# Corner blocks by plain transfers, and the pick for every second tile only

**Profile.** One profiled execution on the slowest core, in us unless ns is written; L12 is line 12 of the kernel. 1 busy time (PEld: TensorE's weight loads), 2 busy tenths in 40 slices (PEclk: granted clock), 3 DMA queues, 4 the chain that ended last, 5 costly groups with the idle time before them and its releaser, 6 DMA issues.

```text
span 2933.2 us, 69824 instructions
## 1 busy us (share of the span) xinstructions
PE 2308.8 (79%) x21314; PEld 1757.2 (60%) x21314; DVE 2023.3 (69%) x3571; ACT 891.6 (30%) x1404; POOL 1685.6 (57%) x1539
## 2 busy tenths in 40 slices
PE   3756597367969896989698969896989698969867
PEld 2433243266657666766676766676667566756746
DVE  6999606644777667766876786678667866696545
ACT  1323004201423332343233324332433243323122
POOL 0000002177767776777677767766777677756772
PEclk9877798677989998999899989998999899989978
DMA  5100120112121212221212221222222212311210
GB/s 113 43 29 29 33 72 0 57 46 49 48 88 46 53 47 91 48 53 45 92 49 51 54 85 46 52 67 65 50 51 81 63 48 52 92 44 41 48 48 18
DMA packets 81316, 160.19 MB, mean 55 GB/s; under 512 B 41663, under 2 KB 46189, under 8 KB 78685
## 3 DMA queue, kind: packets, MB, share of 16 engines
q0 software_dynamic: 49056, 99.65, 13.8%
q1 hardware_dynamic: 22592, 50.90, 4.9%
q10 hardware_dynamic: 9134, 3.81, 0.7%
HBM read 122.80 MB, written 31.46 MB: 53 GB/s over the span
## 4 chain that ended last, share of the span: by engine, by line
PE 56%; DVE 20%; issue 14%; ACT 3%; POOL 3%; POOLq 2%; DMA 1%; DVEq 1%; ACTq 0%; SPq 0%
PE psum L666 15%; PE psum L683 14%; PE psum L560 7%; PE psum L544 5%; PE psum L506 4%; PE psum L647 4%; POOL arena L421 3%; PE psum L531 2%; PE psum L569 2%; PE psum L532 1%; PE psum L525 1%; ACT arena L857 1%; POOLq L433 1%; ACT arena L852 1%; PE psum L636 1%
## 5 line engine op out<-in xcount | busy, mean ns | idle before, releaser
L421 POOL DMA_INDIRECT arena<-corner_table,arena x1519 | 1664.8, 1096 | 719.0 <-issue 569.9
L1342 DVE TENSOR_TENSOR arena<-arena 128x1152 f32<-128x1152 f32 x448 | 582.5, 1354 | 150.6 <-POOLq L406 108.8
L666 PE MATMUL psum<-ident,arena 128*128 128x128 f32 x4608 | 587.0, 283 | 75.8 <-DVE arena L1342 74.4
L683 PE MATMUL psum<-arena 128*128 128x128 f16 x9216 | 545.0, 222 | 61.6 <-issue 53.7
L666 PEld LDWEIGHTS psum<-ident,arena 128*128 128x128 f32 x4608 | 529.0, 147 | 97.8 <-issue 96.9
L683 PEld LDWEIGHTS psum<-arena 128*128 128x128 f16 x9216 | 537.5, 99 | 71.3 <-issue 70.7
L852 ACT ACTIVATE arena<-psum,biasT,w1scale 128x512 f32<-128x512 f32 x512 | 355.3, 781 | 41.5 <-PE psum L544 40.1
L896 ACT ACTIVATE arena<-psum 128x384 f16<-128x384 f32 x192 | 94.1, 490 | 869.9 <-PE psum L636 831.7
L394 POOL MEMSET arena<- 128x16128 f32 x1 | 13.6, 13552 | 477.1 <-DVE scaling L1397 477.1
L560 PE MATMUL psum<-arena,w 128*64 128x512 f32 x1024 | 248.0, 605 | 0.0
L1315 DVE TENSOR_SCALAR arena<-arena,pixel 128x1152 f16<-128x1152 f16 x512 | 225.4, 515 | 3.5 <-ACT arena L896 3.5
(11 more groups left out here) (225 smaller groups left out, 2863.9 us busy)
## 6 DMA issues: line engine op xcount, KB each, us to landing
corner_table<-arena SPq DMA_DIRECT2D x64, 448.0 KB
arena<-corner_table,arena POOLq DMA_INDIRECT x1519
arena<-c_dft SPq DMA_DIRECT2D x16, 1024.0 KB, 4.8
arena<-L_ffn_W ACTq DMA_DIRECT2D x4, 512.0 KB
out_dram<-X SPq DMA_DIRECT2D x8, 256.0 KB
w<-L_ffn_W ACTq DMA_DIRECT2D x2, 512.0 KB
arena<-c_taps SPq DMA_DIRECT2D x1, 392.0 KB
wout<-L_conv_out_w ACTq DMA_DIRECT2D x4, 64.0 KB
```

The lines of the kernel that those rows point to most:

```text
L421: pool.indirect_dma_start(out=ring[:, slot, k, :], out_offset=None, in_=table_rows_of[parity], in_offset=bass.IndirectOffsetOnAxis(ap=ista ...
L666: mm = nc.tensor.matmul(P_TA[g // 4][:, g % 4 * P:(g % 4 + 1) * P], prod[:, slot, k, :], ident[:, :], start=(k == 0), stop=(k == K - 1), i ...
L683: mm = nc.tensor.matmul(P_PICK[p][:, k * P:(k + 1) * P], onehot[:, i, p * PCOLS + k * P:p * PCOLS + (k + 1) * P], tab16[:, part, g, i, :], ...
L1342: V.tensor_tensor(prod[:, slot].rearrange("p k (q c) -> p (k q) c", q=4), ring[:, place].rearrange("p k (q c) -> p (k q) c", q=4), weights ...
```

**Old kernel.**

- median of 3 runs: 2938.25 us (2935.93 to 2943.0)
- the profiled execution, its own time: 2935.0 us
- span of its profile: 2933.2 us
- TensorE (PE) busy: 2308.8 us, 79%
- VectorE (DVE) busy: 2023.3 us, 69%
- GpSimd (POOL) busy: 1685.6 us, 57%
- ScalarE (ACT) busy: 891.6 us, 30%
- granted TensorE clock, mean: 0.905

**Task.**

```python
v = (x @ v_w + v_b).reshape(b, h, w, G, C)                 # G = 8 groups of C = 32
deform = (x @ qd_w + qd_b).reshape(b, h, w, G, K, 2)       # K = 9 taps
scale = (x @ qs_w).reshape(b, h, w, G, K, 1) + dscale
deform = (deform + prior) * sigmoid(scale) * MAX_SCALE
weights = (x @ qw_w + qw_b).reshape(b, h, w, G, K)
px, py = column + deform[..., 0], row + deform[..., 1]     # x0, y0 = floor
samp = gather(y0, x0) * wy0 * wx0 + gather(y0, x0 + 1) * wy0 * wx1 \
     + gather(y0 + 1, x0) * wy1 * wx0 + gather(y0 + 1, x0 + 1) * wy1 * wx1
out = einsum('bhwgkc,bhwgk->bhwgc', samp, weights).reshape(b, h, w, G * C) @ out_w + out_b
```

**Patch.** Tables get a row of 33 zero pixels ahead of the first one (PAD) and hold all eight groups. For the two groups with four unconditional corner taps, SyncE now reads, for each tile, four blocks of 128 consecutive table rows (shifts 0, 1, 32, 33) by plain DMA, without indices; VectorE moves the weights of the taps to the blocks that hold their rows, and marks tiles in which this fails, whose corners GpSimd gathers after all. The pick serves the even tile of a pair; for the odd tile the eighth group is gathered, nine taps into an extra slot.

```diff
+            def corner_blocks(b, parity, pairs):
+                if pairs[0] == 0:
+                    for n in range(VT):
+                        wait_alone(sp, p_tab[n], 16 * (T // VT) * (b + 1))
+                for i in range(2 * pairs[0], 2 * pairs[-1] + 2):
+                    for d in range(GA):
+                        slot = i % 2 * GD + d
+                        wait_alone(sp, g_free[slot], b * (T // 2) + i // 2 + 1)
+                        for r, shift in enumerate(SHIFTS):
+                            first = i * P + shift
+                            sp.dma_start(ring[:, slot, r, :],
+                                         tables[parity][first:first + P, (GP + d) * ROW:(GP + d + 1) * ROW]).then_inc(g_blocks[d + i % 2 * GA], 16)
...
             table_rows(0, 0)
...
+            corner_blocks(0, 0, (0, 1, 2, 3))
+            table_rows(1, 1)
+            with sp.Fori(0, B // 2 - 1) as n:
+                for later in range(2):
+                    b = 2 * n + 1 + later
+                    corner_blocks(b, 1 - later, (0, 1))
+                    result(b - 1)
+                    corner_blocks(b, 1 - later, (2, 3))
+                    table_rows(b + 1, later)
...
# GpSimd
-                        for d in range(GD):
-                            slot = s * GD + d
+                        for d in range(GD) if s == 0 else (0, 1, 2, GD, *range(3, GD)):
+                            slot = s * GD + d if d < GD else EXTRA
...
                             wait_alone(pool, g_free[slot], use + 1)
-                            always = KC if d < GA else 0
-                            for k in range(always):
-                                gather(k)
...
+                            if d == GD:
+                                for k in range(K):
+                                    gather(k)
...
+                            if d < GA:
+                                with pool.If((word & 1) != 0):
+                                    wait_alone(pool, g_blocks[d + s * GA], 16 * KC * (use + 1))
+                                    pool.sem_inc(g_again, 1)
+                                    for k in range(KC):
+                                        gather(k)
...
# VectorE, samples: indices and weights
+                corners = spots[:, :, :, 0:KC]
+                for j in range(KC):
+                    compared = V.tensor_tensor(same[j][:, :, :, 0:KC], corners,
+                                               around[:, :, :, j:j + 1].broadcast_to([P, T, GA, KC]), ALU.is_equal)
+                link(V.tensor_tensor(apart, around[:, :, :, :], corners, ALU.subtract))
+                for g in range(GA):
+                    found = V.tensor_reduce(out=regular[:, :, g], in_=same_all[:, :, :, g, 0:KC], op=ALU.add, axis=AX.XY)
+                link(found)
+                link(V.tensor_scalar(regular, regular, KC - 0.5, None, ALU.is_gt))
+                V.tensor_scalar(astray, regular, -1.0, 1.0, ALU.mult, ALU.add)
+                link(V.tensor_tensor(apart, apart, regular.unsqueeze(3).broadcast_to([P, T, GA, KC]), ALU.mult))
+                for j in range(KC):
+                    part = same[j][:, :, :, 0:KC]
+                    kept = V.tensor_tensor(part, part, regular.unsqueeze(3).broadcast_to([P, T, GA, KC]), ALU.mult)
+                link(V.tensor_tensor(corners, corners, apart, ALU.add))
+                for j in range(KC):
+                    own = same[j][:, :, :, j]
+                    kept = V.tensor_tensor(own, own, astray, ALU.add)
...
                 for j in range(KC):
-                    shifted = V.tensor_tensor(moved[j], near[:, :, :, KC:K, :],
-                                              same[j].unsqueeze(4).broadcast_to([P, T, GA, KL, 4]), ALU.mult)
+                    shifted = V.tensor_tensor(moved[j], near,
+                                              same[j].unsqueeze(4).broadcast_to([P, T, GA, K, 4]), ALU.mult)
...
-                link(V.tensor_tensor(near[:, :, :, 0:KC, :], near[:, :, :, 0:KC, :], gain, ALU.add))
+                link(V.tensor_tensor(near[:, :, :, 0:KC, :], gain, gain, ALU.max))
...
# VectorE, interpolate
-                            if g >= GP:
+                            if g >= GP or s == 1:
...
-                        if not last:
-                            one_hot(tile + 1)
+                        if s == 1 and not last:
+                            one_hot(pair_of(tile0) + 1)
```

More of the change, by code:

```diff
@@ L32 @@
 U32 = mybir.dt.uint32
+U16 = mybir.dt.uint16
 I32 = mybir.dt.int32
@@ L68 @@
 SHIFTS = (0, 1, WW, WW + 1)
+PAD = SHIFTS[-1]
+SLOTS = 2 * GD + 1
+EXTRA = 2 * GD
+SEQUENCE = (*range(GD + 3), EXTRA, *range(GD + 3, 2 * GD))
+IDX_COLS = G * K
 MAX_SCALE = 6.0
@@ L94, in constants @@
     grid = np.stack([np.tile((p % WW)[:, None], (1, T)), p[:, None] // WW + (P // WW) * np.arange(T)[None, :]], 2)
-    goff = np.tile(np.repeat(np.arange(GD), K)[None, :], (P, 1))
+    goff = np.tile(np.repeat(np.arange(GP, G) + PAD * G, K)[None, :], (P, 1))
     pixel = np.arange(T)[None, :] * P + p[:, None]
@@ L209, in beside @@
                 f"p t ({' '.join(names)}) -> p t {' '.join(names)}", **{n: s for n, s in zip(names, shape)})
-        same = [beside(GA * KL * j, GA, KL) for j in range(KC)]
-        gain = beside(GA * KL * KC, GA, KC, 4)
-        moved = [beside(lo, GA, KL, 4) for lo in (144, 184, 224, 72)]
+        same = [beside(GA * K * j, GA, K) for j in range(KC)]
+        same_all = D[:, :, 0:GA * K * KC].rearrange("p t (j g k) -> p t j g k", j=KC, g=GA)
+        gain = beside(72, GA, KC, 4)
+        apart = beside(104, GA, KC)
+        spare = x0.rearrange("p t s l -> p t (s l)")
+        moved = [beside(lo, GA, K, 4) for lo in (144, 216)] + \
+            [spare[:, :, lo:lo + 72].rearrange("p t (a b c) -> p t a b c", a=GA, b=K) for lo in (0, 72)]
         rest = beside(130, GA, KL)
+        astray, regular = (D[:, :, lo:lo + GA] for lo in (140, 142))
         hat1, u1 = pos, sg
@@ L226, in build @@
         ex, wts, top, den = two(T, E), two(T, E), two(T), two(T)
-        vt = [two(GD, 4, GC), two(GD, 4, GC)]
+        shared = two(G * ROW)
+        rows16 = shared[:, 0:PARTS * PCOLS // 2].bitcast(F16).rearrange("p (a n) -> p a n", a=PARTS)
+        vt = [shared.rearrange("p (g q c) -> p g q c", g=G, q=4), two(G, 4, GC)]
         for buffer in (gt_eq, XX.rearrange("p t c -> p (t c)")):
-            vt.append(buffer[:, 0:GD * ROW].rearrange("p (g q c) -> p g q c", g=GD, q=4))
+            vt.append(buffer[:, 0:G * ROW].rearrange("p (g q c) -> p g q c", g=G, q=4))
         w4 = two(2 * T, S, 4)
-        idx = two(2 * T, GD * K, dt=U32)
-        istage = two(2, GD * K, dt=U32)
+        idx = two(2 * T, IDX_COLS, dt=U16)
+        istage = two(2, IDX_COLS, dt=U32)
         idx16 = two(2 * T, GP * K, dt=F16)
-        istage16 = two(2, 2 * 16, dt=F16)
-        ring = two(2 * GD, K, ROW)
+        istage16 = two(2 * 16, dt=F16)
+        ring = two(SLOTS, K, ROW)
         onehot = two(T, PARTS * PCOLS, dt=F16)
-        rows16 = two(PARTS, PCOLS, dt=F16)
         tab16 = two(2, GP, T, ROW, dt=F16)
@@ L278, in build @@
         p_tab = [sem(f"p_tab{n}") for n in range(VT)]
+        p_pad = sem("p_pad")
+        g_blocks, g_again = [sem(f"g_blocks{n}") for n in range(2 * GA)], sem("g_again")
         n_link = sem("n_link")
         g_staged = [sem("g_staged0"), sem("g_staged1")]
-        g_landed = [sem(f"g_landed{n}") for n in range(2 * GD)]
-        g_free = [sem(f"g_free{n}") for n in range(2 * GD)]
-        g_ready = [sem(f"g_ready{n}") for n in range(2 * GD)]
+        g_landed = [sem(f"g_landed{n}") for n in range(SLOTS)]
+        g_free = [sem(f"g_free{n}") for n in range(SLOTS)]
+        g_ready = [sem(f"g_ready{n}") for n in range(SLOTS)]
         ring_set, p_cov, p_covsum, p_mask, m_link = sem("ring_set"), sem("p_cov"), sem("p_covsum"), sem("p_mask"), sem("m_link")
-        x_staged = [sem("x_staged0"), sem("x_staged1")]
+        x_staged = sem("x_staged")
         x_rows, x_rowscp, x_onehot, x_picked, x_weighted = (sem("x_rows"), sem("x_rowscp"), sem("x_onehot"),
@@ L337, in build @@
         out_rows = out.rearrange("b (t r) w c -> (r w) b t c", t=T)
-        table_rows_of = [t.rearrange("n p (g r) -> (n p g) r", g=GD) for t in tables]
+        table_rows_of = [t.rearrange("n (g r) -> (n g) r", g=G) for t in tables]
         LOADS = 2 + 5
@@ L377, in _ @@
             table_rows(0, 0)
[L378 to L384, removed]
+            sp.wait_ge(p_pad, 32)
+            corner_blocks(0, 0, (0, 1, 2, 3))
[7 more added lines that the diff above has]
+                    table_rows(b + 1, later)
+            corner_blocks(B - 1, 1, (0, 1))
+            result(B - 2)
+            corner_blocks(B - 1, 1, (2, 3))
+            result(B - 1)
             sp.wait_ge(s_out, 16 * B)
@@ L395, in _ @@
             pool.wait_ge(ring_set, 1)
-            due = [pool.alloc_register(f"due{slot}") for slot in range(2 * GD)]
-            for slot in range(2 * GD):
```

(90 more changed lines are left out.)

52 lines of the change are left out of this document (29 added, 23 removed).

**Effect.** Faster: a run takes 1.8% less time than it did.

| | before | after |
|---|---|---|
| median | 2940.62 us (4 runs) | 2887.6 us (4 runs, 2883.51 to 2893.1) |
| ratio, 95% interval | | 0.9824 (0.9802 to 0.9846) |
| span of the profile | 2933.2 us | 2891.3 us |
| TensorE busy | 2308.8 us | 2105.1 us |
| VectorE busy | 2023.3 us | 1959.8 us |

What follows compares the result with a forecast made beforehand. TensorE was taken to bound the kernel, with GpSimd nearly as full. About 310 us for odd picks, less 48 for preparation and about 20 to 30 for the odd tile, left 235: 2938 to about 2703, predicted 2705 us, range 2645 to 2800.

Steps and rivals of the forecast that it cites:

- the odd tile's pick: TensorE, odd tile of each pair: 8.20 us plus 1.50 us waiting for one-hot rows, 32 times, about 310 us off the chain.
- The allowance for GpSimd: Odd tile: about 20 to 30 us deducted, as VectorE's eight products outlast the transposes and GpSimd is now tighter.
- GpSimd was 93% full: GpSimd before the change: 795 gathers at 1.41 us each make 1118 of 1200 us, so it is nearly as full as TensorE.
- The gathers taken away: GpSimd: 512 gathers lost and 288 gained, put at 22 fewer per image, 31 us less of its time.
- the case against the change: Odd tile: plain transfers and nine new gathers arrive late, 10 us lost per pair, time 3010 us; slower given 0.06.
- some 1300: GpSimd: gathers left in the whole kernel after the change, from 1519, with a few for irregular tiles.
- The preparation of samples: VectorE: some twenty small operations added, four multiplies and four reductions widened to 576; 6 us per image, 48 us in all.
- The plain transfers: DMA reads of the corner blocks: they run a pair ahead and should be hidden, at no cost.
- The direction: Whole kernel: faster with chance 0.92, within 0.3% 0.02, slower 0.06.

**Why the prediction was wrong.**

**The failed step: the odd tile's pick was priced at TensorE's 8.2 us plus its 1.5 us wait, 9.7 us for each of 32 pairs, 310 us in all, because the chain of waits ran through it.** This is the main cause of the outcome: with TensorE's new order in place, removing the 32 picks was worth 88 us. That is the difference between the kernel with the corner blocks alone, which keeps every pick (2928.5 us), and the changed kernel with its nine new gathers per pair left out (2840.7 us), 2.7 us a pick. With the even tile's output also added later by VectorE it was 128 us, 4.0 us a pick, still less than half of the price. Matmuls put back as unread work show where the rest went: in 14 odd tiles ahead of which VectorE runs a layer norm they cost 9.8 us, 0.7 us each; in 14 others 74 us, 5.3 us each. That is 84 us for 28 tiles where I had counted 272. The chain named TensorE, but in the odd tile of the third pair, where such a norm stands, TensorE was busy 20.68 us and VectorE 20.07 us of the same 20.90 us. A chain shows the engine that comes last, not how far behind the next one is. With the pick gone TensorE stood idle 6.94 us waiting for the norm and the first product. The Trainium skill ("Perfetto Trace Analysis", section Optimization Strategy) says that a kernel can have several regimes, with the most-contended engine changing from one to the next. The trace agrees that stages of this kernel differ: TensorE's and VectorE's busy times are 0.6 us apart in this tile and 5.6 us apart in the first pair's odd tile, which has no norm.

**What came on top in those tiles.** TensorE's new order was a term that the prediction did not have. The change also moved the even tile's projection on TensorE behind the first three sums of the odd tile, and these wait for the norm. So VectorE waited 5.1 us for it in the odd tile of the third pair of one image, and that tile grew from 20.9 to 26.0 us. With the addition of that output moved to the tile's end, such a tile took 21.5 to 23.1 us, so this wait was on the path; but the whole kernel gained nothing (2895.2 us), because VectorE then waited for gathers instead, 165.8 us against 119.7. With the nine new gathers left out as well, the same move gained 41 us.

**The allowance for GpSimd was too small, and its place was wrong.** I took 20 to 30 us off for the eight products and the tighter GpSimd together. Leaving out the nine new gathers per pair gained 47 us. With both those gathers and the projection's wait out of the way the kernel took 2800 us: still 95 us above the forecast. My reading that GpSimd was 93% full before the change was a count of its own time, not of anyone waiting: with the corner blocks alone, 508 gathers fewer, an image became 6.9 us longer, and only the ends of the run gained, 46.5 us. That half alone took 2928.5 us against 2936.0. The prediction had put these gathers at nothing and charged the half 48 us; that this miss went the other way, by some 55 us, hid part of the first one.

**Slips in the sums.** The gathers taken away were put at 22 per image, 31 us; 1519 less some 1300 over eight images is 27, or 38 us at 1.41 us each, and the trace shows 27.5. This did not enter the forecast. In the case against the change, 10 us on each of 32 pairs on top of 2703 us would be 3023 us, not 3010.

**Right.** The gathers came to 1299, forecast "some 1300". The preparation of samples was estimated at 6 us more per image and cost 6.9: from the index copy ahead of it to its end 46.0 us before and 52.9 us after, in the mean of seven images. The plain transfers seem hidden: no wait of VectorE in the profile after is put down to them. The direction was right too.

**The balance.** The corner blocks gave 7.5 us: 46.5 us at the ends of the run, less about 7 us for each of six images. Without the odd picks, and with the new order on TensorE, 88 us more were gained, and the nine new gathers of each odd tile cost 47. That is 48 us; the 53 us of the result are against a slightly slower median of the kernel before (2940.6 us, not 2936.0). The steps add up by construction, as each kernel is taken against the next. What is independent is the unread work: 84 us for 28 tiles, against 88 us for all 32.

Not settled: how much of the loss is the clock alone. The dummy picks restore the clock and occupy TensorE in one edit, so the two were not separated. Nor was the projection tried ahead of the three sums on TensorE. After the change the stretch from the even tile of pair 2 to that of pair 3 varied from 68.2 to 76.5 us between images. The nine new gathers are behind that, as without them all six took 68.2 or 68.3 us; but the waits for gathers in the long ones are only 2.7 to 4.1 us, and two of them show a granted clock of 0.95 and 0.91 where a short one had 1.00, so how the loss divides between the wait and the clock is open.

**What to carry to other kernels.**

Before pricing work taken off the engine that the chain names, cut one period into stages and put the busy times of all engines side by side in each. As long as the others keep their work, a stage gets no shorter than the busy time of the second engine. Here that left 0.8 us of 20.9 in one tile (VectorE), and in another 4.8 us of 20.1 (GpSimd, 15.30 us) or 5.7 (VectorE). The second of these tiles became 3.5 us shorter. The bound is for one stage alone: the pair around it gained 7.0 us, as VectorE's one-hot rows had left its even tile too. Ask what ran under the work that is taken away, and what in the engine's order had come ahead of a wait and now stands behind it. A full engine on which nobody waits gives nothing back when it is relieved.

**What the runs showed of the hardware.**

Taking work off TensorE made its remaining work slower: the transposes of the sums went from 283 to 297 ns in the mean. The mean granted clock fell from 0.905 to 0.868, and in the odd tile with a norm from 1.00 to 0.80. After 6.94 us of idle time nine transposes took 2.15 us at a granted clock of 0.50, the lower of the two levels (1.2 GHz); with 8.20 us of unread matmuls in that gap they took 1.15 us at 2.4 GHz, and the tile was 1.9 us shorter than without them (1.4 us in the mean of seven images). The Trainium skill ("TensorE: Matmul & The Clock Gate", section "What's actually happening") says that the throttled state is the default and that activity releases it; the trace agrees, with a granted clock of 0.50 behind the idle time and of 1.00 again after three sums. Over the kernel this did not pay: the 14 unread picks cost 9.8 us.

A gather took GpSimd 1.06 to 1.10 us in the mean, and the median gap ahead of the next one was 0.305 us, before the change and after it. The mean gap grew from 0.32 to 0.68 us through few long waits (23.6 us the longest).
